# Two-layer message-passing network: the last linear map of the second edge loop is moved from the edges to the nodes, the sums are stored 384 wide, and the carries are added into the rows

**Trace summary.** How to read it: one execution, slowest core, us unless ns; L and a number is a source line. 1 busy time by engine, 2 the same in 40 slices (tenths; PEclk the granted TensorE clock), 3 DMA queues, 4 the chain that set the end, 5 groups by cost and what they waited for, 6 DMA issues and landing times. The chain is left out here.

```text
span 10377.2 us, 242847 instructions
## 1 busy us (share of the span) xinstructions
PE 8712.9 (84%) x60566; PEld 7678.3 (74%) x60981; DVE 8306.1 (80%) x20777; ACT 6415.5 (62%) x19251; POOL 6874.3 (66%) x5672
## 2 busy tenths in 40 slices
PE   0748888888888888888888858999999999999960
PEld 0547777777777777777777744479999999999950
DVE  2569999999999999999999965556666666666656
ACT  1448888888888888888888852245555555555530
POOL 0578888888888888888888845255555555555547
PEclk9999999999999999999999975589999999999985
DMA  5334444444444444444444431145555555555542
GB/s 186 96 81 108 107 107 109 109 107 108 108 109 108 107 109 109 108 107 108 109 108 107 108 105 51 34 126 138 138 138 138 138 138 138 138 138 138 138 108 76
DMA packets 1124435, 1178.15 MB, mean 114 GB/s; under 512 B 251618, under 2 KB 917220, under 8 KB 1122340
## 3 DMA queue, kind: packets, MB, share of 16 engines
q0 software_dynamic: 264736, 455.21, 19.7%
q1 hardware_dynamic: 420356, 442.07, 14.9%
q10 hardware_dynamic: 439296, 280.35, 8.7%
HBM read 838.46 MB, written 338.48 MB: 113 GB/s over the span
## 5 line engine op out<-in xcount | busy, mean ns | idle before, releaser
L1437 POOL DMA_INDIRECT m_gs<-conv_table,m_pack x1664 | 1781.5, 1071 | 1566.8 <-issue 1108.7
L649 POOL DMA_INDIRECT feat_d<-dst_table,e_pack x1664 | 2413.2, 1450 | 507.2 <-issue 506.9
L649 POOL DMA_INDIRECT feat<-src_table,e_pack x1664 | 2025.4, 1217 | 516.6 <-issue 498.8
L1515 ACT ACTIVATE m_orow<-bank 128x322 f32<-128x322 f32 x832 | 365.8, 440 | 1448.6 <-PE bank L1576 1448.6
L1553 PE MATMUL bank<-m_eq,m_mid 128*128 128x128 f32 x9984 | 1226.4, 279 | 0.0
L1553 PEld LDWEIGHTS bank<-m_eq,m_mid 128*128 128x128 f32 x9984 | 1147.4, 192 | 94.1 <-issue 94.1
L901 PE MATMUL bank<-ha,eq 128*128 128x164 f32 x3328 | 666.8, 351 | 396.1 <-issue 393.1
L978 PE MATMUL bank<-ident,stg 128*128 128x128 f32 (+1 forms) x4992 | 750.1, 309 | 250.8 <-DVE stg L689 250.7
L871 ACT ACTIVATE st<-bank 128x512 f32<-128x512 f32 (+1 forms) x1248 | 668.9, 592 | 408.6 <-PE bank L978 338.1
L978 PEld LDWEIGHTS bank<-ident,stg 128*128 128x128 f32 (+1 forms) x4992 | 647.7, 155 | 343.9 <-DVE stg L689 333.6
L961 PE MATMUL bank<-W,prods 96*128 96x160 f32 x3328 | 840.4, 334 | 62.7 <-ACT av L855 53.4
(11 more groups left out here) (268 smaller groups left out, 24872.8 us busy)
## 6 DMA issues: line engine op xcount, KB each, us to landing
agg<-orow ACTq DMA_DIRECT2D x416, 336.0 KB
agg<-m_orow ACTq DMA_DIRECT2D x416, 322.0 KB
e_drow<-in_dst_flat SPq DMA_DIRECT2D x416, 256.0 KB
m_drow<-in_dst_flat SPq DMA_DIRECT2D x416, 256.0 KB
e_xs<-rbf_parts SPq DMA_DIRECT2D x832, 48.0 KB
m_xs<-rbf_parts SPq DMA_DIRECT2D x832, 48.0 KB
feat<-src_table,e_pack POOLq DMA_INDIRECT x1664
feat_d<-dst_table,e_pack POOLq DMA_INDIRECT x1664
```

The source lines that it names most:

```text
L649: pool.indirect_dma_start(out=out[:, j, 0:D], out_offset=None, in_=table, in_offset=bass.IndirectOffsetOnAxis(ap=idx[s][:, col + j:col + j ...
L1437: pool.indirect_dma_start(out=gs[s][:, j, :], out_offset=None, in_=conv_table, in_offset=bass.IndirectOffsetOnAxis(ap=idx[s][:, j:j + 1], ...
```

**Starting point.**

- median of 3 runs: 10379.26 us (10377.04 to 10379.32)
- the profiled execution: 10378.97 us, span 10377.2 us
- TensorE (PE) busy: 8712.9 us, 84%
- TensorE weight loads (PEld) busy: 7678.3 us, 74%
- VectorE (DVE) busy: 8306.1 us, 80%
- ScalarE (ACT) busy: 6415.5 us, 62%
- GpSimd (POOL) busy: 6874.3 us, 66%
- moved: 1178.15 MB, 114 GB/s

**Task.**

```python
w = silu(edge_scalars @ Wfc1') @ Wfc2'             # w0, w1 (64 each), w2, w3 (32 each)
e0, e1 = f0[edge_src], f1[edge_src]                # mapped nodes, gathered per edge
mid0 = w0 * e0 * sh0                               # 64
mid1 = w3 * einsum('eum,em->eu', e1, sh1) / sqrt(3)  # 32
mid2 = w1[:, :, None] * e0[:, :, None] * sh1[:, None, :]   # 64 x 3
mid3 = w2[:, :, None] * e1 * sh0[:, :, None]       # 32 x 3
cnt = clip(segment_sum(ones, edge_dst), 1)
n0, n1, n2, n3 = (segment_sum(m, edge_dst) / cnt for m in (mid0, mid1, mid2, mid3))
scal, vec = concat([n0, n1]), concat([n2, n3])     # 96, and 96 x 3: 384 in all
alpha = scal @ Wa * a * inv96                      # 1
out_s = scal @ Wl2_s * a * inv96                   # 64
out_v = einsum('num,uv->nvm', vec, Wl2_v) * a * inv96      # 32 x 3: 161 with alpha
x = layernorm(x + sc + alpha * concat([out_s, out_v]))
```

**Modification.** The second edge loop no longer maps. `eq` is now the stationary operand and `mid_` the moving one, so the sums come out edge-major, one matmul of 384 columns for each tile, and go as rows of 384 channels, in two halves of 192, to two tables, in which the four tiles of a group are interleaved (`(g p j)`). Setup computes where each tile's leading row and each node's last row lie in that order (`fix_idx`, `row_idx1`), with a row of zeros for nodes without edges. `carry_add` takes the place of the second carry scan: it scans 384 channels and adds the carries into the rows of the first destination of each tile, by scatters that accumulate. The node step gathers two halves for each tile of nodes, transposes them on TensorE, maps them with the weights `W4`, whose columns are now in the order of the output, and adds the product with the gain to the residual. The first carry scan is as before.

```diff
-AGG1 = D + 1
+AGG1 = 3 * P
+HALF1 = AGG1 // 2
...
+        agg1 = [dram(f"agg1_{h}", (EP + 1, HALF1)) for h in range(2)]
         carry0 = dram("carry0", (NT + 1, AGG0))
-        carry1 = dram("carry1", (NT + 1, AGG1))
...
+def carry_add(nc, ctx, sem, banks, ident, ins, agg, fix_idx, NT, chain):
...
+            @block.gpsimd
+            def _(pool):
+                for h in range(2):
+                    pool.wait_ge(back_out, NQ * (h + 2))
+                    settle(pool)
+                    for b in range(SB):
+                        pool.indirect_dma_start(
+                            out=agg[h], out_offset=bass.IndirectOffsetOnAxis(ap=fix_idx[:, b:b + 1], axis=0),
+                            in_=back[h][:, b, :], in_offset=None, compute_op=ALU.add).then_inc(added, 16)
+                pool.wait_ge(added, 32 * SB)
...
+            @block.scalar
+            def _(act):
+                for j in range(TG):
+                    for h in range(2):
+                        act.dma_start(last[j:P:TG, :, HALF1 * h:HALF1 * h + HALF1],
+                                      agg[h][0:NT * P].rearrange("(b t p j) c -> j p t b c", t=P // TG, p=P, j=TG)
+                                      [j, P - 1]).then_inc(loaded, 16)
...
+                for i in range(3):
+                    dve.memset(carried[i][:, 0:1], 0.0).then_inc(shifted, 1)
+                    dve.wait_ge(turned_out, NQ * (i + 1))
+                    ch.link(dve.tensor_tensor_scan(val[i][:, :], go_on[:, :], val[i][:, :], 0.0, ALU.mult, ALU.add))
+                    ch.wait()
+                    dve.tensor_tensor(carried[i][:, 1:NT], val[i][:, 0:NT - 1], cut[:, 1:NT], ALU.mult)\
+                        .then_inc(shifted, 1)
...
-        sums = [sb(f"sums{k}", [P, 512]) for k in range(3)]
-        orow = [sb(f"orow{i}", [P, TG, AGG1]) for i in range(2)]
+        orow = [sb(f"orow{i}", [P, 2, TG, HALF1]) for i in range(2)]
...
-        agg_v = agg1.rearrange("(g j p) c -> g p j c", j=TG, p=P)
+        agg_v = [a[0:NG * TG * P].rearrange("(g p j) c -> g p j c", j=TG, p=P) for a in agg1]
...
-                        for k in range(3):
-                            act.wait_ge(summed, 3 * t.n + (k + 1))
-                            need(act, mapped, 2 * t.n)
-                            act.activation(sums[k][:, :], banks[3 + k][:, :], ACT.Copy).then_inc(sums_out, 1)
                         if not (isinstance(t.base, int) and t.base == 0 and t.slot < 2):
-                            act.wait_ge(out_done[q], t.base * 8 + 16 * (t.slot // 2))
-                        for b in range(2):
-                            act.wait_ge(mapped, 2 * t.n + (b + 1))
-                            act.activation(orow[q][:, 2 * b:2 * b + 2, :],
-                                           banks[6 + b][:, 0:2 * AGG1].rearrange("p (t c) -> p t c", t=2), ACT.Copy)\
+                            act.wait_ge(out_done[q], t.base * 16 + 32 * (t.slot // 2))
+                        for j in range(TG):
+                            act.wait_ge(summed, 4 * t.n + (j + 1))
+                            act.activation(orow[q][:, :, j, :],
+                                           banks[3 + j][:, 0:AGG1].rearrange("p (h c) -> p h c", h=2), ACT.Copy)\
                                 .then_inc(row_out, 1)
                     if mid:
 
                         m = g.back(1)
                         act.wait_ge(u_made, 2 * (m.n + 1))
-                        need(act, summed, 3 * (m.n - 2))
+                        need(act, summed, 4 * (m.n - 3))
                         for j in range(TG):
                             last = act.activation(mid_[m.slot][:, j, 0:S], u[:, j, 0:S], ACT.Copy,
                                                   scale=Y[m.slot][:, j, 0:1])
                         last.then_inc(scaled, 1)
                     if tail:
-                        act.wait_ge(row_out, 2 * (t.n + 1))
-                        act.dma_start(agg_v[bass.ds(t.n, 1)].squeeze(0), orow[q][:, :, :])\
-                            .then_inc(out_done[q], 16)
+                        act.wait_ge(row_out, 4 * (t.n + 1))
+                        for h in range(2):
+                            act.dma_start(agg_v[h][bass.ds(t.n, 1)].squeeze(0), orow[q][:, h, :, :])\
+                                .then_inc(out_done[q], 16)
                 steps(act, NG, step, 4)
...
-                        for k in range(3):
-                            need(pe, sums_out, 3 * t.n - 2 + k)
-                            for j in range(TG):
-
-                                mm = pe.matmul(banks[3 + k][:, P * j:P * j + P], mid_[t.slot][:, j, P * k:P * k + P],
-                                               eq[t.slot][:, j, :], start=True, stop=True)
-                            mm.then_inc(summed, 1)
+                        for j in range(TG):
+                            need(pe, row_out, 4 * t.n - 3 + j)
+                            pe.matmul(banks[3 + j][:, 0:AGG1], eq[t.slot][:, j, :], mid_[t.slot][:, j, :],
+                                      start=True, stop=True).then_inc(summed, 1)
                     if mid:
                         m = g.back(1)
                         pe.wait_ge(hid_made, m.n + 1)
                                            wt("Wfc2"), start=True, stop=True)
                             if j % 2:
                                 mm.then_inc(weights, 1)
-                    if tail:
-                        pe.wait_ge(sums_out, 3 * t.n + 3)
-                        for j in range(TG):
-                            if j % 2 == 0:
-                                need(pe, row_out, 2 * t.n - 1 + j // 2)
-                            c, e = AGG1 * (j % 2), slice(P * j, P * j + P)
-                            o = banks[6 + j // 2]
-
-                            pe.matmul(o[:, c:c + 161], sums[0][:, e], wt("W4a"), start=True, stop=False)
-                            pe.matmul(o[:, c + 65:c + 161], sums[1][:, e], wt("W4b"), start=False, stop=False)
-                            mm = pe.matmul(o[:, c + 97:c + 161], sums[2][:, e], wt("W4c"), start=False, stop=True)
-                            if j % 2:
-                                mm.then_inc(mapped, 1)
                 steps(pe, NG, step, 4)
...
+                    for j in range(U):
+                        for h in range(2):
+                            pool.indirect_dma_start(
+                                out=ga[q][:, j, HALF1 * h:HALF1 * h + HALF1], out_offset=None, in_=agg1[h],
+                                in_offset=bass.IndirectOffsetOnAxis(ap=idx_s[q][:, j:j + 1], axis=0))\
+                                .then_inc(gathered[q], 16)
+                batches(pool, NB, step)
...
+                    pe.wait_ge(gathered[a.q], a.of_parity(32 * U))
+                    need(pe, added, a.n)
+                    for t in range(U + 1):
+                        if t < U:
+                            need(pe, T_out, a.n * U + (t - 1))
+                            for k in range(3):
+                                mm = pe.transpose(banks[t % 2][:, P * k:P * k + P],
+                                                  ga[a.q][:, t, P * k:P * k + P], ident[:, :])
+                            mm.then_inc(T, 1)
+                        if t >= 1:
+                            k = t - 1
+                            pe.wait_ge(T_out, a.n * U + t)
+                            o = banks[4 + k // 3][:, (k % 3) * OUT:(k % 3 + 1) * OUT]
+                            for i, w in enumerate(W4):
+                                mm = pe.matmul(o, turned[k % 2][:, P * i:P * i + P], wt(w), start=i == 0, stop=i == 2)
+                            mm.then_inc(proj, 1)
+                batches(pe, NB, step)
...
+                    for i, (t0, count) in enumerate(THIRDS):
+                        o = banks[4 + i][:, 0:count * OUT].rearrange("p (t c) -> p t c", c=OUT)
+                        dve.wait_ge(proj, a.n * U + (t0 + count))
+                        ch.link(dve.tensor_tensor(gain[:, t0:t0 + count], inv2[:, a.tiles(t0, count)], o[:, :, 0],
+                                                  ALU.mult))
+                        ch.wait()
+                        for t in range(t0, t0 + count):
+                            x = X1[:, a.tiles(t), :].squeeze(1)
+                            last = dve.scalar_tensor_tensor(out=x, in0=o[:, t - t0, 1:OUT], scalar=gain[:, t:t + 1],
+                                                            in1=x, op0=ALU.mult, op1=ALU.add)
+                            if t < U - 1:
+                                ch.link(last)
+                    last.then_inc(added, 1)
...
-        w4[96 + C * x:96 + C * x + C, 65 + C * x:97 + C * x] = L1["Wl2_v"][64:]
-        w4[192 + S * x:192 + S * x + S, 65 + C * x:97 + C * x] = L1["Wl2_v"][:64]
-    parts["W4a"], parts["W4b"], parts["W4c"] = w4[:128], w4[128:256, 65:], w4[256:, 97:]
+        w4[96 + C * x:96 + C * x + C, 65 + c3 + x] = L1["Wl2_v"][64:]
```

(115 more changed lines are left out.)

194 lines of the change are left out of this document (117 added, 77 removed).

**Estimate beforehand.** GpSimd, then transfers, were to bound the second loop at 6.1 us a group. 10379 - 680 saved there + 90 (carries 50, node step 30, setup 10) = 9790 us, 8 times in 10 between 9600 and 10020.

**After the run.** New time over old: 0.9301, so faster.

| | before | after |
|---|---|---|
| median | 10379.29 us (10377.04 to 10379.46) | 9655.32 us (9645.79 to 9656.92) |
| ratio | | 0.9301, 95% interval 0.9285 to 0.9317 |
| the profiled execution, its span | 10378.97 us, 10377.2 us | 9656.92 us, 9655.1 us |
| moved | 1178.15 MB | 1374.36 MB |

The account below looks back on a forecast made before the run.

Parts of the forecast that it names:

- 6.1 us a group: Second edge loop: period forecast after the change, down from 7.73 us; 416 groups save 1.63 us each, 680 us.
- GpSimd's gathers: Second edge loop: four gathers a group become the first limit, 5.5 us, or 6.1 to 7.0 at first-loop gather times.
- The transfers: Second edge loop: next limit after GpSimd, 4.25 us a group plus up to 1.8 for wider rows, at most 6.1 us.
- The rival that the prediction named: Second edge loop: TensorE at clock 0.5 needs 9.4 us a group, kernel about 11160 us; called unlikely, slower given 0.04.
- The carries: Behind the second loop: 26 scatters at about 1.4 us on GpSimd, two more loads and a third scan, some 50 us more.
- The node step: Last node step: wider gathered rows, added transposes and maps on TensorE, a longer last batch, some 30 us on its 311.
- Setup: Setup of the kernel: costs about 10 us more.

**Why the kernel became faster, and where the prediction missed.**

**The cause.** In the second edge loop TensorE was busy without a break, 7.73 us for a group of 512 edges, and 3.03 us of them were the map from 384 to 161 channels. The map now runs once for a node. Taking only these matmuls out of the old kernel (two short ones stayed in their place) brought it from 10379.3 to 9483.4 us, with narrow rows and channel-major sums unchanged; putting matmuls of the same sizes into the new one brought it from 9655.3 back to 10363.7 us. TensorE's time for the map is the gain, and the edge-major form is not what makes it: the loop took 2484.7 us with the whole change and 2339.0 us with only the map gone. Of the 3.03 us a group 1.81 were gained (7.78 to 5.97), because other limits then show.

**What limits the loop now.** The prediction took 6.1 us a group, GpSimd first and the transfers next. The group takes 5.97 us, and the sum, 9790 us, came out 135 us too high: 72 us in the loop, 53 us in the node step, 9 us ahead of the loop. That 6.1 lies so near 5.97 is partly luck: the gathers were put 0.5 us too high, and 0.4 us of other time, about half of it late loads, were left out.

- GpSimd's gathers as the largest term of the new loop were right, the size of the term was not. The prediction let a gather grow towards the 1217 to 1450 ns of the first loop. It took 1088 ns after, 1071 before, so four gathers with their gaps need 4 x (1.088 + 0.30) = 5.55 us, not 6.1. In the changed kernel itself no engine is full, and GpSimd stands still for 7% of the time beyond its gaps. With the loads issued earlier it worked almost without a break and the kernel took 9562.7 us; with half of the gathers on top of that it took 9344.2 us, 5.21 us a group, and VectorE was busy 94% of the loop.
- Of the 0.4 us that a group takes beyond these 5.55, about half was not in the prediction at all: loads that come late, and what TensorE's clock makes of them. `drow`, the copy of the destinations, is issued last of five loads, after the products of the group four before are done. On the timeline after, these products ended at 7993.14 us, the other four loads took SyncE until 7996.80 us, when `drow` was issued, and TensorE began with it at 8002.09 us. At the start of the loop before, with no stores and few gathers in flight, the same load was issued at 6778.50 us and used at 6783.66 us. So some 5 us passed between issue and use, with the wide stores or before any. From the products to the matmul that is 8.95 us. In the old loop TensorE, busy without a break at 7.73 us a group, did not wait for it; here TensorE had finished the group before at 8000.03 us. Taking `drow` alone out of what the matmul waits for brought the kernel to 9574.2 us, and TensorE then waited for `xs`, the edge features that it multiplies, loaded just before (209.4 of 2100 us). Issuing the loads when their own slots are free brought it to 9562.7 us, 93 us less (0.22 us a group).
- TensorE waits for `drow` for 282.7 of 2200 us. After the wait of 2.06 us at 8002.09 it was granted 0.64 of its clock, and took 4.37 instead of 2.85 us for the sums. Of 358 groups between 7000 and 9200 us, about 100 had sums longer than 3.2 us, together some 180 us of TensorE's time more than at 2.85.
- This is the behaviour that the Trainium skill describes in "TensorE: Matmul & The Clock Gate", section "HAM oscillation — how this bites in real kernels": TensorE waits for a load, and the work after the wait runs at the lower clock. The trace agrees, with 0.64 after the wait and 1.00 in the next group, and a mean of 0.90 in the loop against 0.96 with the earlier loads; the wait here, 2.06 us, is shorter than those of the section's example.
- The transfers were named as the next limit, at up to 6.1 us a group. They were not: a share of 0.80 of 5.94 us is 4.8 us, and with half of the bytes stored, their share fell from 0.80 to 0.65, and the kernel took 9626.0 us, 29 us less, with overlapping intervals (0.9264 to 0.9295 of the time before, against 0.9285 to 0.9317). The share was a poor sign, since it rose to 0.84 in the faster run with the earlier loads.

**The rival that the prediction named**, TensorE at its low clock throughout, would have given 11160 us. The clock did fall, but in some groups only: the mean of the loop was 0.90.

**Behind the loop.** The carries were forecast at +50 us and cost +51.6: 26 scatters take 1.59 us each on GpSimd, where 1.4 was assumed. The node step was forecast at +30 us and became 23 us shorter; here the sign was wrong. The prediction priced the new work on TensorE and not what the step lost: VectorE no longer masks, adds and scales the gathered rows (busy 206.6 us before, 140.4 after), and GpSimd's 196 gathers, which follow one another nearly without a break, fell from a mean of 1157 ns to 997, which is 31 us. TensorE's maps fit beside them. Setup was forecast at +10 us; everything up to the second loop together grew by 0.9 us.

That the gathers shorten with VectorE's work fits what the Trainium skill says in "SBUF — State Buffer", section "Who interferes with whom": a VectorE instruction with two inputs in SBUF is in the way of a GpSimd instruction that reads SBUF. The trace after agrees: in the last node step half of the gathers took 0.95 us or less, and the longest, at 9606.09 us, took 2.08 us beside a VectorE instruction with two such inputs (from 9606.03 us, 1.33 us long). No run here took VectorE's work away alone, and the gathered rows changed as well, so that the whole 31 us come from this is argued and not shown.

**What stays open.** The old loop without the map ran at 5.62 us a group, the new one with early loads at 5.75. The packs are issued last there and GpSimd waited 40.6 of 2000 us for them, against 13.4, which would be some 0.08 us a group; the rest was not taken apart, nor what a group takes there beyond the 5.55 us of the gathers.

**What to carry to other kernels.**

When the limiting engine loses work, add up every other engine with the gaps between its instructions: GpSimd looked 55% busy in the old loop, but four gathers with their 0.3 us gaps were 5.5 of 7.73 us and became the limit. Then ask whether the loads keep up with the new pace: a prefetch of four groups covered the 5 us from issue to use at 7.73 us a group and no longer at 5.97. Let each load go out when its own slot is free, and do not let the first matmul of a group wait for data that it does not read.

**What the hardware showed.**

- Loading one row of 2 KB into 128 partitions took about 5 us from issue to the matmul that waited for it, both at the start of the old loop (5.16 us) and in the midst of the new one (5.29 us).
- After one wait of TensorE of 2.06 us the sums behind it took 1.5 us more, at a granted clock of 0.64 over 4.30 us.
- A scatter that accumulates into 128 rows of 768 bytes held GpSimd for 1.59 us (mean of 26), a gather of such rows for 1.00 us (mean of 196; half of them took 0.95 us or less), and in the loop 0.30 us passed from one gather to the next.
